# Feed-forward of a perceiver layer on eight cores: GpSimd's order around the variance's root, and normalisation and output in column halves

## The chip, the cores and the metric

The kernel runs on the 8 cores of one Trainium2 chip. Each core computes one of 8 batch entries with a copy of all the weights, and the cores do not talk to each other. The metric is the device time of the slowest core, in microseconds (us). The engines of a core are named as in the profile: PE is TensorE, DVE is VectorE, ACT is ScalarE, POOL is GpSimd, SP is the engine that issues the transfers.

## The reference

For each batch entry, x is 128 tokens of 512 columns. Three parts follow each other, each on the sum of what came before: cross-attention to a context, segment attention, and a mixture-of-experts attention with a feed-forward behind it. The last one is what the change touches:

```
def _ln(x, g, b):
    m = jnp.mean(x, -1, keepdims=True)
    v = jnp.mean(jnp.square(x - m), -1, keepdims=True)
    return (x - m) * jax.lax.rsqrt(v + EPS) * g + b
...
    src2 = _moe_attn(src, Wq, Wk, Wv, Wo, Wsel_v, Wsel_o)
    src = src + src2
    src = _ln(src, ln1_g, ln1_b)
    src2 = jax.nn.relu(src @ W1 + b1) @ W2 + b2
    src = src + src2
    return _ln(src, ln2_g, ln2_b)
```

Here `src` is (128, 512), `W1` is (512, 2048) and `W2` is (2048, 512), all float32. The layer's output is x plus this.

## The kernel before

The 128 tokens are the 128 partitions throughout. The weights from segment attention on come as a stream of 48 pieces of 512 x 512 float32 (1 MB each). A piece is kept as float32 and used whole, or split into a bf16 high part and a bf16 low part, so that a product takes three bf16 matmuls (`split_product`, lines 53 to 55: high x high, high x low, low x high). ScalarE makes the high parts (`WeightStream.high`, line 204: a cast of 128x2048), and either VectorE or GpSimd makes the low part, the piece minus its high part (`WeightStream.low`, line 216: one `tensor_tensor` of 128x2048 with both inputs in SBUF). Which of the two does it is a table in `WeightStream`; of the four pieces of W1, w1 0 to w1 3, only w1 1, the second, is GpSimd's.

Every engine runs its instructions in the order in which they are written, waiting on semaphores. The order is written out by hand. The blocks of the mixture of experts (`expert_attention`) and of the feed-forward (`feed_forward`) follow each other on each engine without a barrier.

At the end of the mixture of experts, VectorE adds the last two column halves of the output product to `x_norm` (called `y` in the feed-forward) and takes their statistics (`add_half`). Then the feed-forward begins:

- VectorE runs `Norm.affine`: it aggregates the statistics (line 132), adds EPS (line 133), subtracts the mean and multiplies by the gain (line 126, `scalar_tensor_tensor`, both tensor inputs in SBUF), waits for the root, and multiplies by it and adds the offset (line 128, the same form, 512 columns).
- GpSimd's `Norm.root` (line 113) raises the variance to the power -1/2, a 128x1 `tensor_tensor`. It waits for VectorE's line 133.
- TensorE first runs 11 products that only keep its clock up (`keep_clock`, line 63), waits for the normalised `y`, transposes its four blocks (`turn`, line 264), runs 5 more of the clock-keeping products, and then the 4 x 48 matmuls with W1 (line 53 to 55), then W2.
- Between them ScalarE copies the transposed halves out as bf16 (line 1405) and VectorE makes their low parts (line 1427), a half of 256 columns at a time. Both work on PSUM and SBUF.

Behind that VectorE makes the low parts of w1 2, w1 3 and w2 2. At the end the second normalisation runs the same `affine` into `x`, and SP writes the 128x512 result to memory in one transfer.

On GpSimd, `expert_attention` ends with `stream.low(pool, "pool", len(stream.split))`, which makes all the low parts that are its own, w1 1's as the last. The block of `feed_forward` holds only the two roots.

Of the kernel before, what the change touches and what calls it, by code (L numbers as in the profile page):

```python
# [13 lines left out]
P = 128  # L14
# [68 lines left out]
def halves(x):  # L83

    return [x[:, i * D // 2:(i + 1) * D // 2] for i in range(2)]
# [16 lines left out]
class Norm:  # L102
# [19 lines left out]

    def affine(self, dve, link, out, x, gain, offset):

        self.variance(link)
        link.now(self.nc.vector.scalar_tensor_tensor(x, x, self.mean_var[:, 0:1], gain, ALU.subtract, ALU.mult))
        dve.wait_ge(self.rstd_ready, self.n)
        return self.nc.vector.scalar_tensor_tensor(out, x, self.mean_var[:, 1:2], offset, ALU.mult, ALU.add)

# [131 lines left out]
def turn(nc, out, x, identity):  # L261

    for c in range(x.shape[1] // P):
        ins = nc.tensor.transpose(out[:, c * P:(c + 1) * P], x[:, c * P:(c + 1) * P], identity)  # L264
    return ins
# [795 lines left out]
def expert_attention(nc, block, sem_of, residual, earlier, x, x_norm, identity, power, stream, wsel, wsel_in, cos, sin, x_stats, y_stats):  # L1061
# [5 lines left out]
    with ExitStack() as ctx:  # L1067
# [36 lines left out]
        by_pe = Steps(sem("by_pe"), pe_names)  # L1104
# [7 lines left out]
        norm = Norm(nc, sem, power, stats[:], mean_var[:])  # L1112
# [14 lines left out]
        @block.gpsimd  # L1127
        def _(pool):
            pool.wait_ge(*residual)
            for e in range(E):  # L1130
                nc.gpsimd.memset(order[:, e:e + 1], float(E - e)).then_inc(order_ready, 1)
            norm.root(pool)
            pool.wait_ge(*by_dve.after("rotated1"))
            stream.low(pool, "pool", len(stream.split))

# [196 lines left out]
def feed_forward(nc, block, sem_of, residual, earlier, x, y, identity, power, stream, rows, b1, rows_in, out_dram, y_stats):  # L1332

    FT = F // P
    NP = F // D
    COLS = [slice(i * D // 2, (i + 1) * D // 2) for i in range(2)]
    with ExitStack() as ctx:
# [3 lines left out]
        def sem(name):  # L1341
            return sem_of(f"ff_{name}")
# [4 lines left out]
        bank = [ctx.enter_context(nc.psum_tensor(f"ff_bank{i}", [P, D], F32)) for i in range(6)]  # L1347
        by_pe = Steps(sem("by_pe"), ["yT"] + [f"h{i}" for i in range(NP)] + ["y0", "y1"])
        by_act = Steps(sem("by_act"), ["yT0", "yT1"] + [f"h{i}" for i in range(NP)])
# [4 lines left out]
        @block.sync  # L1354
        def _(sp):
            sp.wait_ge(ended, 1)
            sp.dma_start(out_dram, x).then_inc(stored, 16)
            sp.wait_ge(stored, 16)

# [3 lines left out]
        def half_bank(i):  # L1363
            return bank[5 * i][:, 0:2 * P].rearrange("p (c k) -> p c k", c=2)

        @block.gpsimd
        def _(pool):
            norm.root(pool, 1)
            norm.root(pool, 2)

        @block.tensor
        def _(pe):
            idle = stream.some(pe, "w1", 0)
            keep_clock(nc, bank[1], idle, 11)
            pe.wait_ge(normed, 1)
            turn(nc, bank[0], y[:, 0:2 * P], identity[:])
            turn(nc, bank[5], y[:, 2 * P:4 * P], identity[:]).then_inc(*by_pe.step("yT"))
            keep_clock(nc, bank[1], idle, 5)
# [22 lines left out]
        def _(act):  # L1401
            stream.high(act, stream.index("w1", NP - 1) + 1, released)
            act.wait_ge(*by_pe.after("yT"))
            for i in range(2):
                nc.scalar.copy(yT[:, 0, 2 * i:2 * i + 2, :], half_bank(i)).then_inc(*by_act.step(f"yT{i}"))
            act.wait_ge(rows_in, 96)
            for i in range(UNSPLIT):
                act.wait_ge(*by_pe.after(f"h{i}"))
                for k in range(D // P):
                    f = DC * i + k  # L1410
# [8 lines left out]
        def _(dve):  # L1419
# [3 lines left out]
            norm.stats = y_stats  # L1423
            norm.affine(dve, link, y, y, rows["ln1_g"][:], rows["ln1_b"][:]).then_inc(normed, 1)
            for i in range(2):
# [14 lines left out]

            dve.wait_ge(normed, 1)
            link.now(nc.vector.tensor_tensor(y, y, rows["b2"][:], ALU.add))
# [5 lines left out]
            norm.stats = half_stats[:]  # L1448
            norm.affine(dve, link, x, y, rows["ln2_g"][:], x).then_inc(ended, 1)

# [101 lines left out]
```

## Time and profile before

| what | value |
|---|---|
| median of 3 runs | 368.8 us (367.85 to 389.45) |
| profiled execution, its own time | 368.41 us |
| its span on the slowest core (core 6) | 366.6 us |
| spans of the 8 cores | 359.3 to 366.6 us |
| granted clock of TensorE, mean of core 6 | 0.948 |
| busy share of the span: PE, DVE, ACT, POOL | 91%, 65%, 55%, 50% |

The profile shows one execution. Its span runs from the first to the last instruction of a core, and 1.8 us of the time lie outside it. Busy shares are means over the whole kernel; the change lies in the last 35 us, so that these are what is to be read. A granted clock of 1.00 is 2.4 GHz and one of 0.50 is 1.2 GHz. "Idle before" in square brackets is the time in which the engine had nothing to run, with what ended it.

### The profile page before, as it was taken

What the parts mean: (1) busy time and instruction counts of PE and PEld (TensorE: products, weight loads), DVE (VectorE), ACT (ScalarE), POOL (GpSimd) and SP (SyncE); (2) the same over time, 40 slices, a digit from 0 to 9 for tenths busy, and PEclk for the clock granted to TensorE, in tenths of its full rate; (3) what the DMA queues carried; (4) which work ended last, traced back from release to release, by engine and by line L of the source; (5) the groups of instructions that cost most, each with busy time, mean ns of one, the idle gap of its engine ahead of it and who ended that gap; (6) DMA issues with size and microseconds to landing.
All of it is one profiled execution on the core that took longest, in us unless ns stands there. A gap on an engine that the chain in (4) does not pass through costs nothing.

```text
span 366.6 us, 7438 instructions; the slowest of 8 cores (359.3 to 366.6 us)
## 1 busy us (share of the span) xinstructions
PE 334.3 (91%) x2972; PEld 231.4 (63%) x2994; DVE 237.6 (65%) x400; ACT 200.7 (55%) x309; POOL 182.3 (50%) x118
## 2 busy tenths in 40 slices
PE   8795779999999998886899989999999997997993
PEld 8572735896697587664696744654555554555982
DVE  0754675565666667856304469656988999677753
ACT  2543246766767775786143332752776776673600
POOL 6217005554565654544126800980499999765001
PEclk9998889999999999968588999999999999999997
DMA  6999331310330034998299999997999999920000
GB/s 151 288 289 204 93 71 45 89 45 17 79 96 9 22 96 116 198 255 259 88 277 338 341 338 341 342 311 232 291 337 333 343 348 333 358 106 1 3 2 29
DMA packets 17220, 68.89 MB, mean 188 GB/s; under 512 B 4684, under 2 KB 4876, under 8 KB 10786
## 3 DMA queue, kind: packets, MB, share of 16 engines
q1 hardware_dynamic: 16658, 68.13, 60.9%
q8 instruction: 24, 0.39, 0.5%
q0 software_dynamic: 528, 0.28, 0.3%
q14 instruction: 10, 0.08, 0.1%
HBM read 61.37 MB, written 0.26 MB: 168 GB/s over the span
## 4 chain that ended last, share of the span: by engine, by line
PE 36%; DVE 6%; POOL 4%; issue 2%; ACT 2%; DVEq 0%
PE ma_psV L244 6%; PE sa_bank L244 4%; POOL halves L216 4%; DVE halves L216 3%; PE ma_psY L53 3%; PE ma_psY L54 2%; PE ma_psY L55 2%; PE ma_quad L264 2%; PE ff_bank L244 2%; PE ma_psV L54 2%; PE ma_psV L55 2%; PE ma_psV L53 2%; PE ff_bank L53 2%; PE ff_bank L54 1%; PE ff_bank L55 1%
## 5 line engine op out<-in xcount | busy, mean ns | idle before, releaser
L630 POOL TENSOR_TENSOR xa_pT<-xa_probs,xa_pT 128x512 bf16<-128x512 f32 x55 | 64.2, 1168 | 71.2 <-ACT xa_pT L771 71.2
L216 POOL TENSOR_TENSOR halves<-raw,halves 128x2048 bf16<-128x2048 f32 x13 | 63.5, 4895 | 32.5 <-ACT halves L204 32.5
L204 ACT CAST halves<-raw 128x2048 bf16<-128x2048 f32 x25 | 47.5, 1903 | 16.9 <-PE ma_psV L55 9.5
L817 DVE TENSOR_REDUCE xa_row_max<-xa_psS 128x1 f32<-128x512 f32 x64 | 43.0, 687 | 20.1 <-PE xa_psS L656 20.1
L769 ACT ACTIVATE xa_probs<-xa_psT 128x512 f32<-128x512 f32 x64 | 38.0, 597 | 29.9 <-PE xa_psT L668 28.8
L53 PE MATMUL xa_psP<-halves,context 128*128 128x128 bf16 x256 | 45.9, 223 | 0.0
L54 PE MATMUL xa_psP<-halves,context 128*128 128x128 bf16 x256 | 45.7, 223 | 0.0
L55 PE MATMUL xa_psP<-halves,context 128*128 128x128 bf16 x256 | 45.7, 223 | 0.0
L216 POOL TENSOR_TENSOR halves<-context,halves 128x2048 bf16<-128x2048 f32 x7 | 34.1, 4889 | 22.2 <-DVE ma_pT L1284 18.0
L771 ACT ACTIVATE xa_pT<-xa_psT 128x512 bf16<-128x512 f32 x60 | 35.6, 593 | 0.0
L216 DVE TENSOR_TENSOR halves<-raw,halves 128x2048 bf16<-128x2048 f32 x12 | 32.4, 2702 | 1.6 <-ACT halves L204 1.6
L684 PEld LDWEIGHTS xa_psO<-xa_v_parts,xa_pT 128*128 128x128 bf16 x512 | 22.2, 100 | 13.7 <-DVE xa_o_tokens L853 3.5
L684 PE MATMUL xa_psO<-xa_v_parts,xa_pT 128*128 128x65 bf16 (+1 forms) x512 | 25.5, 190 | 4.4 <-DVE xa_pT L831 1.9
L656 PE MATMUL xa_psS<-xa_k_lanes,xa_q_lanes 97*128 97x512 bf16 x64 | 24.1, 384 | 5.8 <-DMA xa_k_lanes<-xa_k_hi 3.0
L54 PE MATMUL xa_psP<-context,halves 128*128 128x512 bf16 x64 | 25.3, 395 | 3.0 <-DVE context L811 2.5
L54 PEld LDWEIGHTS xa_psP<-halves,context 128*128 128x128 bf16 x256 | 25.6, 100 | 1.1 <-issue 0.2
L668 PE MATMUL xa_psT<-xa_q_lanes,xa_k_lanes 99*128 99x128 bf16 x256 | 26.0, 226 | 0.0
L53 PEld LDWEIGHTS xa_psP<-halves,context 128*128 128x128 bf16 x256 | 25.6, 100 | 0.2
L55 PEld LDWEIGHTS xa_psP<-halves,context 128*128 128x128 bf16 x256 | 25.5, 100 | 0.0
L55 PE MATMUL xa_psP<-context,halves 128*128 128x512 bf16 x64 | 25.2, 394 | 0.0
L53 PE MATMUL xa_psP<-context,halves 128*128 128x512 bf16 x53 | 21.3, 402 | 3.7 <-DVE xa_v_parts L845 3.7
L53 PE MATMUL ma_psY<-halves,ma_gatedT 128*128 128x512 bf16 x60 | 22.8, 380 | 2.0 <-DVE ma_gatedT L1322 1.9
(252 smaller groups left out, 751.6 us busy)
## 6 DMA issues: line engine op xcount, KB each, us to landing
raw<-in_stream SPq DMA_DIRECT2D x32, 1024.0 KB, 15.4
context<-in_stream SPq DMA_DIRECT2D x16, 1024.0 KB, 15.9
xa_k_lanes<-xa_k_hi SPq DMA_DIRECT2D x64, 64.0 KB, 2.0
xa_k_lanes<-in_ctx SPq DMA_DIRECT2D x4, 512.0 KB, 9.6
xa_v_parts<-in_ctx SPq DMA_DIRECT2D x4, 512.0 KB, 16.6
xa_k_lanes<-xa_k_lo SPq DMA_DIRECT2D x32, 64.0 KB, 2.0
xa_wqo<-in_xattn_wq SPq DMA_DIRECT2D x1, 1024.0 KB, 13.4
xa_wqo<-in_xattn_wo SPq DMA_DIRECT2D x1, 1024.0 KB, 7.3
```

The costliest lines, as they stand in the source:

```text
L53: nc.tensor.matmul(out, left_hi[c], right_hi[c], start=(first and c == 0), stop=False)
L54: nc.tensor.matmul(out, left_hi[c], right_lo[c], start=False, stop=False)
L55: ins = nc.tensor.matmul(out, left_lo[c], right_hi[c], start=False, stop=(last and c == n - 1))
L204: (self.nc.scalar.copy(hi, raw) if by == "act" else self.nc.gpsimd.tensor_scalar(hi, raw, 1.0, None, ALU.mult)).then_inc(self.high_done, 1)
L216: engine.tensor_tensor(lo, self.raw[i % self.slots], hi, ALU.subtract).then_inc(self.low_done[by], 1)
L244: ins = nc.tensor.matmul(out, left[c], right[c], start=(first and c == 0), stop=(last and c == len(left) - 1))
L630: nc.gpsimd.tensor_tensor(block_of(1, k), probs[:, k, :], block_of(0, k), ALU.subtract).then_inc(s.sem_low["pool"], 1)
L668: ins = nc.tensor.matmul(out[:, i * P:(i + 1) * P], k_lanes[0:LANES, a % (2 * HG), kt * P:(kt + 1) * P], q_lanes[0:LANES, a, :], start=Tru ...
L684: ins = nc.tensor.matmul(to, left, right, start=(first and m == 0), stop=(last and m == 1))
L769: ins = nc.scalar.activation(probs[:, k, :], src, ACT.Exp, scale=DH ** -0.5)
L771: ins = nc.scalar.activation(block_of(0, k), src, ACT.Exp, scale=DH ** -0.5)
L817: nc.vector.tensor_reduce(row_max[:, a % 2, k:k + 1], src, AX.X, ALU.max).then_inc(s.sem_drained["S", "dve"], 1)
```

## The change

On GpSimd the low part of w1 1 moves out of the block of `expert_attention` into that of `feed_forward`, between the two roots: `stream.low` stops ahead of w1 1 in the first block, and the rest is called behind `norm.root(pool, 1)`.

`affine` now runs its last instruction as two, for columns 0 to 255 and 256 to 511, each adding 1 to a semaphore. In the first normalisation TensorE waits for each half, transposes its two blocks and signals ScalarE; ScalarE waits for each half where it waited for all four blocks. In the second normalisation SP sends each half of the output in a transfer of its own, and waits for both at the end.

```diff
--- before.py
+++ after.py
@@ -120,12 +120,13 @@
         dve.wait_ge(self.rstd_ready, self.n)
         return self.nc.vector.tensor_scalar(out, x, self.mean_var[:, 0:1], self.mean_var[:, 1:2], ALU.subtract, ALU.mult)
 
-    def affine(self, dve, link, out, x, gain, offset):
+    def affine(self, dve, link, out, x, gain, offset, done):
 
         self.variance(link)
         link.now(self.nc.vector.scalar_tensor_tensor(x, x, self.mean_var[:, 0:1], gain, ALU.subtract, ALU.mult))
         dve.wait_ge(self.rstd_ready, self.n)
-        return self.nc.vector.scalar_tensor_tensor(out, x, self.mean_var[:, 1:2], offset, ALU.mult, ALU.add)
+        for out, x, offset in zip(halves(out), halves(x), halves(offset)):
+            self.nc.vector.scalar_tensor_tensor(out, x, self.mean_var[:, 1:2], offset, ALU.mult, ALU.add).then_inc(done, 1)
 
     def variance(self, link):
 
@@ -1131,7 +1132,7 @@
                 nc.gpsimd.memset(order[:, e:e + 1], float(E - e)).then_inc(order_ready, 1)
             norm.root(pool)
             pool.wait_ge(*by_dve.after("rotated1"))
-            stream.low(pool, "pool", len(stream.split))
+            stream.low(pool, "pool", stream.index("w1", 1))
 
         @block.tensor
         def _(pe):
@@ -1345,7 +1346,7 @@
         yT, hT, h_full = sb("yT", [P, 2, DC, P], HALF), sb("hT", [P, 2, FT, P], HALF), sb("h_full", [P, FT, P])
         UNSPLIT = sum(kind == "w2" for kind, _ in WHOLE)
         bank = [ctx.enter_context(nc.psum_tensor(f"ff_bank{i}", [P, D], F32)) for i in range(6)]
-        by_pe = Steps(sem("by_pe"), ["yT"] + [f"h{i}" for i in range(NP)] + ["y0", "y1"])
+        by_pe = Steps(sem("by_pe"), ["yT0", "yT1"] + [f"h{i}" for i in range(NP)] + ["y0", "y1"])
         by_act = Steps(sem("by_act"), ["yT0", "yT1"] + [f"h{i}" for i in range(NP)])
         by_dve = Steps(sem("by_dve"), ["yT0", "yT1"] + [f"{n}{i}" for i in range(UNSPLIT, NP) for n in ("full", "h")])
         normed, chain, stored, ended = (sem(n) for n in ("normed", "chain", "stored", "ended"))
@@ -1353,9 +1354,10 @@
 
         @block.sync
         def _(sp):
-            sp.wait_ge(ended, 1)
-            sp.dma_start(out_dram, x).then_inc(stored, 16)
-            sp.wait_ge(stored, 16)
+            for i, cols in enumerate(halves(x)):
+                sp.wait_ge(ended, i + 1)
+                sp.dma_start(halves(out_dram)[i], cols).then_inc(stored, 16)
+            sp.wait_ge(stored, 32)
 
         def released(kind, n):
             return by_pe.after(f"h{n}") if kind == "w1" else earlier(kind, n)
@@ -1366,15 +1368,16 @@
         @block.gpsimd
         def _(pool):
             norm.root(pool, 1)
+            stream.low(pool, "pool", len(stream.split))
             norm.root(pool, 2)
 
         @block.tensor
         def _(pe):
             idle = stream.some(pe, "w1", 0)
             keep_clock(nc, bank[1], idle, 11)
-            pe.wait_ge(normed, 1)
-            turn(nc, bank[0], y[:, 0:2 * P], identity[:])
-            turn(nc, bank[5], y[:, 2 * P:4 * P], identity[:]).then_inc(*by_pe.step("yT"))
+            for i in range(2):
+                pe.wait_ge(normed, i + 1)
+                turn(nc, bank[5 * i], halves(y)[i], identity[:]).then_inc(*by_pe.step(f"yT{i}"))
             keep_clock(nc, bank[1], idle, 5)
             pe.wait_ge(*by_dve.after("yT1"))
             for i in range(NP):
@@ -1400,8 +1403,8 @@
         @block.scalar
         def _(act):
             stream.high(act, stream.index("w1", NP - 1) + 1, released)
-            act.wait_ge(*by_pe.after("yT"))
             for i in range(2):
+                act.wait_ge(*by_pe.after(f"yT{i}"))
                 nc.scalar.copy(yT[:, 0, 2 * i:2 * i + 2, :], half_bank(i)).then_inc(*by_act.step(f"yT{i}"))
             act.wait_ge(rows_in, 96)
             for i in range(UNSPLIT):
@@ -1421,7 +1424,7 @@
             dve.wait_ge(rows_in, 96)
             dve.wait_ge(*residual)
             norm.stats = y_stats
-            norm.affine(dve, link, y, y, rows["ln1_g"][:], rows["ln1_b"][:]).then_inc(normed, 1)
+            norm.affine(dve, link, y, y, rows["ln1_g"][:], rows["ln1_b"][:], normed)
             for i in range(2):
                 dve.wait_ge(*by_act.after(f"yT{i}"))
                 nc.vector.tensor_tensor(yT[:, 1, 2 * i:2 * i + 2, :], half_bank(i), yT[:, 0, 2 * i:2 * i + 2, :], ALU.subtract).then_inc(*by_dve.step(f"yT{i}"))
@@ -1438,7 +1441,7 @@
                 nc.vector.tensor_tensor(hT[:, 1, cols, :], h_full[:, cols, :], hT[:, 0, cols, :], ALU.subtract).then_inc(*by_dve.step(f"h{i}"))
                 stream.low(dve, "dve", stream.index("w2", NP - 1) + 1)
 
-            dve.wait_ge(normed, 1)
+            dve.wait_ge(normed, 2)
             link.now(nc.vector.tensor_tensor(y, y, rows["b2"][:], ALU.add))
             link.now(nc.vector.tensor_tensor(x, x, rows["ln2_b"][:], ALU.add))
             for i, cols in enumerate(COLS):
@@ -1446,7 +1449,7 @@
                 link.now(nc.vector.tensor_tensor(y[:, cols], y[:, cols], bank[(0, 5)[i]][:, cols], ALU.add))
                 link.now(nc.vector.bn_stats(half_stats[:, 6 * i:6 * i + 6], y[:, cols]))
             norm.stats = half_stats[:]
-            norm.affine(dve, link, x, y, rows["ln2_g"][:], x).then_inc(ended, 1)
+            norm.affine(dve, link, x, y, rows["ln2_g"][:], x, ended)
 
 
 SLOTS = 13
```

On GpSimd, before, from the last low parts of the mixture of experts to the end of the program (`halves` are the pieces' high and low parts, `context` and `raw` the float32 pieces; w1 1 is the last row of line 216):

```order
L216 TENSOR_TENSOR halves<-raw,halves 128x2048 [waits high_done] x4
L216 TENSOR_TENSOR halves<-context,halves 128x2048 [waits high_done] x2
L1366 UNCONDITIONAL_BRANCH
L113 TENSOR_TENSOR ff_mean_var<-ff_mean_var,power 128x1 [waits ff_var_ready] x2
L1458 UNCONDITIONAL_BRANCH
```

The same place now:

```order
L217 TENSOR_TENSOR halves<-raw,halves 128x2048 [waits high_done] x4
L217 TENSOR_TENSOR halves<-context,halves 128x2048 [waits high_done]
L1368 UNCONDITIONAL_BRANCH
L113 TENSOR_TENSOR ff_mean_var<-ff_mean_var,power 128x1 [waits ff_var_ready]
L217 TENSOR_TENSOR halves<-context,halves 128x2048 [waits high_done]
L113 TENSOR_TENSOR ff_mean_var<-ff_mean_var,power 128x1 [waits ff_var_ready]
L1461 UNCONDITIONAL_BRANCH
```

One low part of 128x2048 has moved from ahead of the first root to right behind it.

On VectorE, before, from the first normalisation to the low parts of w1 2 and the pieces after it (`ff_yT` is the transposed `y`):

```order
L132 BN_AGGR ff_mean_var<-y_stats 128x2 [waits ma_by_dve,rows_in]
L133 TENSOR_SCALAR ff_mean_var<-ff_mean_var 128x1 [waits ff_chain]
L126 SCALAR_TENSOR_TENSOR x_norm<-x_norm,ff_mean_var,ln_g 128x512
L128 SCALAR_TENSOR_TENSOR x_norm<-x_norm,ff_mean_var,ln_b 128x512 [waits ff_rstd_ready,ff_chain]
L1427 TENSOR_TENSOR ff_yT<-ff_bank,ff_yT 128x256 [waits ff_by_act] x2
L216 TENSOR_TENSOR halves<-context,halves 128x2048 [waits high_done]
```

The same place now:

```order
L133 BN_AGGR ff_mean_var<-y_stats 128x2 [waits ma_by_dve,rows_in]
L134 TENSOR_SCALAR ff_mean_var<-ff_mean_var 128x1 [waits ff_chain]
L126 SCALAR_TENSOR_TENSOR x_norm<-x_norm,ff_mean_var,ln_g 128x512
L129 SCALAR_TENSOR_TENSOR x_norm<-x_norm,ff_mean_var,ln_b 128x256 [waits ff_rstd_ready,ff_chain]
L129 SCALAR_TENSOR_TENSOR x_norm<-x_norm,ff_mean_var,ln_b 128x256
L1430 TENSOR_TENSOR ff_yT<-ff_bank,ff_yT 128x256 [waits ff_by_act] x2
L217 TENSOR_TENSOR halves<-context,halves 128x2048 [waits high_done]
```

The instruction of 512 columns behind the root has become two of 256; nothing changed places.

## Rows read from the trace of the kernel before

**Rows 1.** The page, busy time and share of TensorE over the span, with its instructions.
```profile
PE 334.3 (91%) x2972; PEld 231.4 (63%) x2994; DVE 237.6 (65%) x400; ACT 200.7 (55%) x309; POOL 182.3 (50%) x118
```
**Rows 2.** Chain of waits, 325 to 338 us: start, duration, engine, tile, line.
```profile
328.86 4.98 POOL halves L216
333.84 0.97 POOL ff_mean_var L113
...
334.90 0.76 DVE x_norm L128
...
335.71 0.67 PE ff_bank L264 x4
...
336.40 0.38 ACT ff_yT L1405
...
336.81 0.77 DVE ff_yT L1427 x2
...
337.62 0.23 PE ff_bank L53
```
**Rows 3.** Timeline of VectorE, 332 to 340 us: start, duration, line, operation, operands.
```profile
332.98 1.41 DVE L126 SCALAR_TENSOR_TENSOR x_norm<-x_norm,ff_mean_var,ln_g 128x512 f32<-128x512 f32 x1
...
337.48 2.28 DVE L216 TENSOR_TENSOR halves<-context,halves 128x2048 bf16<-128x2048 f32 x1
```
**Rows 4.** Timelines of VectorE and GpSimd, 361 to 365 us (the second normalisation).
```profile
362.06 0.74 DVE L126 SCALAR_TENSOR_TENSOR x_norm<-x_norm,ff_mean_var,ln_g 128x512 f32<-128x512 f32 x1
363.31 0.75 DVE L128 SCALAR_TENSOR_TENSOR x_tokens<-x_norm,ff_mean_var,x_tokens 128x512 f32<-128x512 f32 x1 [0.51 <-POOL ff_mean_var L113]
...
362.22 0.99 POOL L113 TENSOR_TENSOR ff_mean_var<-ff_mean_var,power 128x1 f32<-128x1 f32 x1 [27.42 <-DVE ff_mean_var L133]
```
**Rows 5.** Timeline of TensorE, 331 to 338 us: the clock-keeping products.
```profile
331.62 2.32 PE L63 MATMUL ff_bank<-halves 128*128 128x512 bf16 x10
...
336.20 1.24 PE L63 MATMUL ff_bank<-halves 128*128 128x512 bf16 x5
```
**Rows 6.** Timelines of VectorE and GpSimd, 259 to 273 us (mixture of experts).
```profile
264.56 2.28 DVE L216 TENSOR_TENSOR halves<-raw,halves 128x2048 bf16<-128x2048 f32 x1
...
268.08 0.68 DVE L1322 TENSOR_TENSOR ma_gatedT<-ma_quad,ma_gatedT 128x512 bf16<-128x512 f32 x1
...
270.34 2.58 DVE L216 TENSOR_TENSOR halves<-raw,halves 128x2048 bf16<-128x2048 f32 x1
...
260.38 4.09 POOL L216 TENSOR_TENSOR halves<-raw,halves 128x2048 bf16<-128x2048 f32 x1 [14.73 <-ACT halves L204]
265.81 4.97 POOL L216 TENSOR_TENSOR halves<-raw,halves 128x2048 bf16<-128x2048 f32 x1 [1.34 <-ACT halves L204]
```
**Rows 7.** Timeline of GpSimd, 179 to 182 us: a root with an instruction behind it.
```profile
179.92 0.57 POOL L113 TENSOR_TENSOR sa_mean_var<-sa_mean_var,power 128x1 f32<-128x1 f32 x1 [9.33 <-DVE sa_mean_var L133]
180.45 0.52 POOL L920 MEMSET sa_v<- 128x512 f32 x1
```
**Rows 8.** TensorE by stretch (length, busy, matmuls, granted clock, DMA), then its timeline.
```profile
28.30:32.00 3.70, 0.00 (x0) 0.95 0.89 186
32.10:34.90 2.80, 2.80 (x7) 0.50 0.89 223
...
337.70:348.20 10.50, 10.50 (x190) 1.00 0.01 2
...
32.02 0.61 PE L53 MATMUL xa_psP<-context,halves 128*128 128x512 bf16 x1 [3.73 <-DVE xa_v_parts L845]
...
34.98 0.42 PE L54 MATMUL xa_psP<-context,halves 128*128 128x512 bf16 x1
```
**Rows 9.** The page, DMA issues: queue, count, KB each, us to landing.
```profile
xa_q_lanes<-xa_q_hi SPq DMA_DIRECT2D x8, 16.0 KB, 1.8
...
out_x<-x_tokens SPq DMA_DIRECT2D x1, 256.0 KB, 2.0
```

## The prediction

> **What bounds the kernel now.** First the page: PE is busy for 91% of the span [rows 1], so TensorE's work is nearly the whole time, and what is to be looked for at the end are its gaps. The chain of waits shows the only large one there [rows 2]: the reader is to see that from 328.86 to 337.62 us the chain isn't on PE. GpSimd finishes the low part of w1 1 (to 333.84), then the root (to 334.81); VectorE multiplies and adds (334.90 to 335.66), PE transposes (335.71), ScalarE copies (336.40), VectorE makes the low parts of yT (336.81), and PE starts on W1 at 337.62. From there its 190 recorded W1 matmuls fill 10.50 of 10.50 us [rows 8], so any shift of 337.62 is a shift of the end. Then the timelines, for who holds up whom. VectorE's first line 126 took 1.41 us, while GpSimd's low part was running [rows 3]; the same instruction at the end took 0.74 us [rows 4].
>
> **The change, step by step.** Up to 332.98 us nothing changes; the low part taken out ran beside VectorE work on PSUM and one SBUF input, which GpSimd's low parts don't lengthen: 0.68 us at 268.08, inside one [rows 6].
>
> *1. The root comes earlier.* With GpSimd idle, line 126 again starts at 332.98 [rows 3], and the first root should do what the second does: start 0.16 us after line 126 (362.06 to 362.22) and take 0.99 us [rows 4]. It runs from 333.14 to 334.13 and not to 334.81 [rows 2]: a gain of 0.68 us.
>
> *2. The low part of w1 1 starts at once.* Its high part is ready (the low part started at 328.86 before [rows 2]), so nothing holds it but the root. A GpSimd instruction behind a root starts about 0.04 us before the root's recorded end: 179.92 + 0.57 = 180.49, next one 180.45 [rows 7]. So it starts at 334.09 and, alone, takes 4.09 us [rows 6]: to 338.18.
>
> *3. The first half of line 128 comes just too late.* Line 128 started 0.09 us after the root's recorded end (334.81 to 334.90 [rows 2]), so its first half is issued at 334.22, 0.13 us behind GpSimd. Both read two inputs from SBUF, and then the rows show one waiting for the other entirely. GpSimd's low part from 265.81 to 270.78 met VectorE's from 270.34 [rows 6]: that ended at 272.92 and took 2.58 us, 2.28 us being its length alone [rows 3], so it ran as if started at 270.64, 0.14 us before GpSimd's recorded end. Line 126 [rows 3] ended at 334.39; minus 0.74 that is 333.65, 0.19 us before the low part's end at 333.84. The other way round too: the GpSimd part from 265.81 started inside VectorE's (264.56 to 266.84) and took 4.97 and not 4.09 us [rows 6]. I take 0.17: the first half runs from 338.18 - 0.17 = 338.01. The trace has no such instruction of 256 columns; between half of 0.75 us [rows 4] and all of it, I take 0.48, since line 1427's 256 columns take about 0.42 (0.77 for two that overlap slightly [rows 2]) and this form is some 0.06 slower. The first half ends at 338.49, the second some 0.41 later at 338.90, where before all of it ended at 335.66.
>
> What each side of that race would give decides the sign, and no row shows GpSimd ahead of VectorE by as little as 0.13 us; the nearest is the root, which loses from 0.16 us behind [rows 4]. The Trainium skill (SBUF — State Buffer, "Who interferes with whom") states that a VectorE instruction with two SBUF inputs contends with a GpSimd instruction that reads SBUF, and that whoever issues first keeps the port for the whole instruction, however small the lead. By that rule GpSimd's lead is enough and the change costs what the sum below gives; without the rule, an instruction that begins with overhead could still lose the port to one issued a tenth later, and the low part would wait instead.
>
> Should VectorE's first half slip in, little changes: the low part, already waiting, takes over when that half ends at 334.70 and ends 3.94 us later (4.97 us less the 1.03 of waiting, 265.81 to 266.84 [rows 6]), at 338.64; the second half then ends near 338.95, and PE needs both.
>
> *4. The halves shorten what follows.* From VectorE's end to PE's start it took 337.62 - 335.66 = 1.96 us [rows 2]. With the first half's transposes and copy out of the way, there remain behind the second half: issue 0.05, two transposes 0.44 (four occupy 0.67), copy 0.38, low part 0.42 and three hand-overs of 0.03: 1.38 us, to 340.28. The five clock-keeping products stand between: the second pair is issued from 338.95, takes 0.25, and they occupy PE for five times 0.215 ((1.24 - 0.38)/4 [rows 5]), 1.08 us, also to 340.28. So 0.58 us are saved here, and no more, because the two come out level. PE starts on W1 at 340.28 and not at 337.62: **+2.66 us**.
>
> *5. The clock.* PE ends its first clock-keeping products at 333.94 [rows 5] and now has nothing until 338.54: 4.6 us, where it was 1.77. At 32.02 us PE came back from 3.73 us of idling to a granted clock of 0.50, 1.2 GHz [rows 8], and took 2.96 us for 7 matmuls of 512 columns that take 1.51 at 2.4 GHz (7 x 0.215 [rows 5]): 1.45 us lost. I take **+1.5 us**, since 4.6 us is beyond 3.73. Bounds: 0, as after the 1.77 us, where it held 1.00 [rows 8], and 3.0, twice that row, if 1.2 GHz lasts twice as long.
>
> *6. The output in halves.* VectorE ends 0.13 us later (0.48 + 0.41 for 0.75), the last transfer being issued at 364.22 for 364.09. A 256 KB transfer lands after 2.0 us and a 16 KB one after 1.8 [rows 9], so half the size saves 0.1 or so, and SP issues the first under the second half. **+0.05 us**; between -0.1 (all of the 0.2 saved) and +0.35, if the second waits for the first.
>
> No cost elsewhere. The low part ends at 338.18, and W1's second piece is needed at 340.28 + 48 x 0.055 [rows 8] = 342.9; that cover is 4.7 us. VectorE makes w1 2's low part 2.66 us later, but PE needs it later by as much. The second root has nothing queued before it.
>
> Sum: 2.66 + 1.5 + 0.05 = 4.2 us on the profiled execution's 368.41, or 372.6; the median of the runs is 0.4 us above that execution, so 373.0 by it. I forecast **372.8 us**, 1.1% slower. About 2%, 7 us, is what a measurement of this kernel can tell from no change.
>
> **The rivals.**
>
> *The clock holds.* Steps 1 to 4 as above, but PE stays at 2.4 GHz: 368.8 + 2.7 = 371.5, or 371.1 on the profiled execution; 371.3. For it: before 337.62 the clock held through 1.77 us. Against: the 3.73 us.
>
> *1.2 GHz lasts longer.* The gap is deep enough for two stretches, and then the five clock-keeping products (1.08 us) take double and W1's first pieces too: 368.6 + 2.7 + 3.0 = 374.3. For it: from step 5, a fall before PE returns costs in both places.
>
> *The order does what it is written for: faster.* Decided by those 0.13 us and by whether the low part can get in between the two halves: if GpSimd asks for the port only after both halves are issued, they run at 334.22 and 334.63 and end by 335.11, PE starts 1.38 us later at 336.49, 1.13 us earlier than before, and the low part, ending at about 338.9, is still ahead of the need at 339.1. That gives 368.8 - 1.1 = 367.7. For it: part of GpSimd's time may be start-up ahead of its first read; held-up GpSimd parts run 0.15 us shorter behind VectorE (3.94 for 4.09), as if 0.15 us of it were that. Against: a start-up of 0.5 us would be needed for both halves.
>
> *The change has no effect:* ruled out by the order, in which the low part is behind the root; only a late high part could hold it back, and that is there 4 us before.
>
> **How the numbers follow.** GpSimd's low part first and the clock falls: 0.55, 372.8 us. Clock holds: 0.22, 371.3. Longer at 1.2 GHz: 0.12, 374.3. Faster: 0.08, 367.7. Something outside these, mostly slower: 0.03. The predicted time is the first's. The range is 370.9 to 375.3: it takes in the first three with step 6's bounds and leaves 0.11 outside. Over 2% slower begins at 376.2, which needs both of the long clock and a bad step 6 or more: 0.03. Over 2% faster would take 7 us out of a 8.8 us gap: 0.01. Within 2%: 0.96.
>
> **What the next profile would show.** Right: the root from 333.1 to 334.1; the low part starting inside its last tenth; the first half of line 129 lasting 4.2 to 4.3 us, the second 0.4 to 0.5; PE idle for 4.6 us; W1 from 340.3 (up to 341.4 at 1.2 GHz); a granted clock of 0.50 for some 3 us behind. Wrong: a first half under 1 us, with the low part lasting 4.5 us or more. If the first is short and the second long, step 3's race went the other way and the time stays. A granted clock of 1.00 throughout takes step 5 out.

## The result, and the profile after

The changed kernel is slower by 1.3%, less than 2% but clear of no difference: ratio to the kernel before 1.0133, with a 95% interval of 1.0093 to 1.0174, medians of 6 runs each 373.25 and 368.56 us. The ratio leaves out one run of each kernel, in a slower state of the chip, that was some 20 us longer. The forecast was 372.8 us with a range of 370.9 to 375.3. The profiled execution took 370.32 us (before 368.41). These two can't be compared directly, because the stages ahead of the change end at different times from one execution and core to the next: VectorE's EPS line (133, now 134), which adds EPS to the variance, starts anywhere from 325.5 to 332.9 us on the eight cores before and from 321.6 to 330.9 now. So all that follows counts from the start of that line on the core shown, which takes this spread out. On core 6 before:

```profile
332.90 0.15 DVE L133 TENSOR_SCALAR ff_mean_var<-ff_mean_var 128x1 f32<-128x1 f32 x1
...
333.80 0.99 POOL L113 TENSOR_TENSOR ff_mean_var<-ff_mean_var,power 128x1 f32<-128x1 f32 x1
```

From 332.90 it took 4.72 us to TensorE's first W1 matmul (337.62 [rows 2]) and 33.7 us to the end of the span; on the other seven cores the two are 4.71 to 4.73 and 33.7 to 33.8 us.

First the timelines of VectorE and GpSimd on core 5 of the changed kernel, as [rows 3] and the first two of [rows 2].

```profile
330.90 0.15 DVE L134 TENSOR_SCALAR ff_mean_var<-ff_mean_var 128x1 f32<-128x1 f32 x1
330.97 0.74 DVE L126 SCALAR_TENSOR_TENSOR x_norm<-x_norm,ff_mean_var,ln_g 128x512 f32<-128x512 f32 x1
332.22 4.20 DVE L129 SCALAR_TENSOR_TENSOR x_norm<-x_norm,ff_mean_var,ln_b 128x256 f32<-128x256 f32 x1 [0.51 <-POOL ff_mean_var L113]
...
331.13 0.99 POOL L113 TENSOR_TENSOR ff_mean_var<-ff_mean_var,power 128x1 f32<-128x1 f32 x1 [6.70 <-DVE ff_mean_var L134]
332.10 4.04 POOL L217 TENSOR_TENSOR halves<-context,halves 128x2048 bf16<-128x2048 f32 x1
```

The summary of line 129 has the two halves apart (count, duration in ns of the shortest, median and longest, first and last start):

```profile
L129 DVE SCALAR_TENSOR_TENSOR x_norm<-x_norm,ff_mean_var,ln_b x2: 472/2338/4204, 332.2 to 336.4; 128x256 f32<-128x256 f32 x2
```

The root now starts 0.23 us behind the EPS line, where it had waited 0.90. The low part is issued at 332.10, 0.12 us ahead of VectorE's first half. That half lasts 4.20 us for work that takes the second 0.47.

Then TensorE's timeline, as [rows 5].

```profile
329.83 2.11 PE L63 MATMUL ff_bank<-halves 128*128 128x512 bf16 x9
336.48 1.11 PE L265 MATMUL ff_bank<-identity,x_norm 128*128 128x128 f32 x4 [4.55 <-DVE x_norm L129]
337.39 2.34 PE L63 MATMUL ff_bank<-halves 128*128 128x512 bf16 x5
339.53 0.31 PE L53 MATMUL ff_bank<-ff_yT,halves 128*128 128x128 bf16 x1
```

Its granted clock by stretch, as [rows 8] (length, busy time and matmuls, granted clock, DMA share, GB/s):

```profile
332.00:336.40 4.40, 0.00 (x0) 0.99 0.00 2
336.50:339.70 3.20, 3.20 (x11) 0.50 0.00 0
339.80:350.00 10.20, 10.20 (x186) 1.00 0.01 2
```

TensorE idles for 4.55 us where it was 1.77, comes back at 1.2 GHz, and runs the five clock-keeping products in 2.34 us for 1.24 [rows 5]. W1 starts 8.63 us behind the EPS line for 4.72, and the span ends 368.5 - 330.9 = 37.6 us behind it for 33.7. On other cores the low clock lasts longer. On core 1, the EPS line and TensorE's first W1 matmul in its timelines:

```profile
321.62 0.15 DVE L134 TENSOR_SCALAR ff_mean_var<-ff_mean_var 128x1 f32<-128x1 f32 x1
...
330.24 0.31 PE L53 MATMUL ff_bank<-ff_yT,halves 128*128 128x128 bf16 x1
```

and the stretch at the low clock:

```profile
326.30:333.10 6.80, 5.91 (x37) 0.51 0.00 0
```

There W1 starts 8.62 us behind the EPS line too, but its first matmuls run at half speed, and the span (360.5 us) ends 38.9 us behind. Core 4 shows the same. On cores 2 and 6 the clock was at 1.2 GHz as long, but fell earlier, 2.4 us before TensorE had work again (on core 2 at 332.87), so that less work ran under it. The stretch on core 2, whose span ends 38.1 us behind its EPS line:

```profile
330.50:337.20 6.70, 4.33 (x22) 0.50 0.00 0
```

The other four cores are like core 5 and end 37.6 to 37.8 us behind. The eight cores lose 3.9 to 5.1 us against the kernel before, 4.35 on average; the 4.9 us of the runs' ratio (3.4 to 6.4 by its interval) lie in that range.

VectorE's last halves:

```profile
365.30 0.88 DVE L129 SCALAR_TENSOR_TENSOR x_tokens<-x_norm,ff_mean_var,x_tokens 128x256 f32<-128x256 f32 x2 [0.51 <-POOL ff_mean_var L113]
```

and the row on the output among the transfers, as the second of [rows 9] (count, size of one, us from issue to landing):

```profile
out_x<-x_tokens SPq DMA_DIRECT2D x2, 128.0 KB, 1.8
```

VectorE ends 0.13 us later (0.88 for 0.75 [rows 4]), and a transfer of half the size lands 0.2 us sooner.

### The profile page after: what moved, and what is told of

It is laid out like the page before. It is cut to its first block, busy times and chain, and to the rows that moved or that the text cites. A ratio compares the mean times of both kernels' runs of the same rounds, so it can differ in the third digit from the quotient of the medians.

```text
span 368.5 us, 7463 instructions; the slowest of 8 cores (360.5 to 368.5 us)
## 1 busy us (share of the span) xinstructions
PE 334.4 (91%) x2994; PEld 228.4 (62%) x2994; DVE 240.9 (65%) x402; ACT 200.4 (54%) x309; POOL 181.2 (49%) x118
## 4 chain that ended last, share of the span: by engine, by line
PE 38%; DVE 7%; POOL 3%; issue 2%; ACT 1%; DVEq 0%
PE ma_psV L245 6%; PE sa_bank L245 4%; DVE halves L217 3%; PE ma_psY L53 3%; PE ma_psY L54 3%; PE ma_psY L55 3%; PE ma_quad L265 2%; POOL halves L217 2%; PE ff_bank L245 2%; PE ma_psV L53 2%; PE ma_psV L55 2%; PE ma_psV L54 2%; PE ff_bank L53 1%; PE ff_bank L55 1%; PE ff_bank L54 1%
## 5 line engine op out<-in xcount | busy, mean ns | idle before, releaser
L53 PE MATMUL xa_psP<-halves,context 128*128 128x128 bf16 x256 | 44.4, 219 | 0.0
L55 PE MATMUL xa_psP<-halves,context 128*128 128x128 bf16 x256 | 44.3, 219 | 0.0
L54 PE MATMUL xa_psP<-halves,context 128*128 128x128 bf16 x256 | 44.3, 219 | 0.0
L217 POOL TENSOR_TENSOR halves<-context,halves 128x2048 bf16<-128x2048 f32 x7 | 33.1, 4753 | 19.7 <-DVE ma_pT L1285 18.0
L53 PE MATMUL xa_psP<-context,halves 128*128 128x512 bf16 x64 | 25.8, 403 | 4.6 <-DVE context L812 2.5
L54 PE MATMUL xa_psP<-context,halves 128*128 128x512 bf16 x64 | 26.0, 406 | 0.0
L55 PE MATMUL xa_psP<-context,halves 128*128 128x512 bf16 x64 | 26.0, 406 | 0.0
L54 PEld LDWEIGHTS xa_psP<-halves,context 128*128 128x128 bf16 x256 | 25.1, 98 | 1.2 <-issue 0.3
L53 PEld LDWEIGHTS xa_psP<-halves,context 128*128 128x128 bf16 x256 | 25.1, 98 | 0.4 <-issue 0.3
L55 PEld LDWEIGHTS xa_psP<-halves,context 128*128 128x128 bf16 x256 | 25.0, 98 | 0.0
L669 PEld LDWEIGHTS xa_psT<-xa_q_lanes,xa_k_lanes 99*128 99x128 bf16 x256 | 19.4, 100 | 8.7 <-issue 2.8
```

Of the source, the lines that this page charges most:

```text
L53: nc.tensor.matmul(out, left_hi[c], right_hi[c], start=(first and c == 0), stop=False)
L54: nc.tensor.matmul(out, left_hi[c], right_lo[c], start=False, stop=False)
L55: ins = nc.tensor.matmul(out, left_lo[c], right_hi[c], start=False, stop=(last and c == n - 1))
L217: engine.tensor_tensor(lo, self.raw[i % self.slots], hi, ALU.subtract).then_inc(self.low_done[by], 1)
L669: ins = nc.tensor.matmul(out[:, i * P:(i + 1) * P], k_lanes[0:LANES, a % (2 * HG), kt * P:(kt + 1) * P], q_lanes[0:LANES, a, :], start=Tru ...
```

## The experiments

The theory was that of the prediction: GpSimd's low part and VectorE's instructions with two inputs in SBUF shut each other out for a whole instruction (what one of them then keeps from the other is called the port), issue order decides, and the idle TensorE then loses its clock. The rivals: the halves cost the time, the clock costs nothing, or the hold has another cause. The kernels are gathered in a table at the end of this section.

**1. The low part behind both halves.**

```diff
             norm.root(pool, 1)
+            pool.wait_ge(normed, 2)
             stream.low(pool, "pool", len(stream.split))
```

> The changed kernel, but GpSimd waits for both halves of the normalisation before it starts the low part of w1 1. Theory (the low part, issued a tenth of a microsecond ahead of VectorE's first half, holds the SBUF read port for its whole length): both halves last about 0.47 us each, TensorE starts on W1 3.6 us after VectorE's line 134 starts (4.72 before the change, 8.4 to 8.6 with it), the clock stays at 1.00, and the time is 1.1 us below the kernel before: ratio 0.997. The low part then ends about when TensorE wants w1 1, so 0.2 us may be lost there. Rival (the halves themselves, their extra wait and the second transfer cost the time): it stays above 371 us, ratio over 1.007.

Measured: ratio 0.9967 (0.9925 to 1.001). VectorE, GpSimd and TensorE on core 3, whose EPS line starts at 331.89:

```profile
333.22 0.88 DVE L129 SCALAR_TENSOR_TENSOR x_norm<-x_norm,ff_mean_var,ln_b 128x256 f32<-128x256 f32 x2 [0.51 <-POOL ff_mean_var L113]
335.38 5.03 DVE L217 TENSOR_TENSOR halves<-context,halves 128x2048 bf16<-128x2048 f32 x1
...
334.18 4.08 POOL L217 TENSOR_TENSOR halves<-context,halves 128x2048 bf16<-128x2048 f32 x1 [1.06 <-DVE x_norm L129]
...
335.52 0.23 PE L53 MATMUL ff_bank<-ff_yT,halves 128*128 128x128 bf16 x1
```

Both halves together take 0.88 us. The hold hasn't gone: it has moved to VectorE's low part of w1 2, 5.03 us for 2.28, which nobody waits for. W1 starts at 3.63 us. TensorE waits 0.1 us for the low part of w1 1, of the 0.2 that were expected. One wait turns a loss of 3.9 us or more into a gain of 1.1 by the trace; by the runs' times there is no measurable difference from the kernel before, but the kernel is clearly faster than the changed one.

**2. The halves alone.** GpSimd's order is that of before:

```diff
-            stream.low(pool, "pool", stream.index("w1", 1))
+            stream.low(pool, "pool", len(stream.split))
...
             norm.root(pool, 1)
-            stream.low(pool, "pool", len(stream.split))
             norm.root(pool, 2)
```

> The changed kernel with GpSimd's order of before: the low part of w1 1 ahead of the first root; the column halves and the two output transfers stay. Theory (port): the halves alone save 0.6 us, with TensorE on W1 4.1 us after line 134 instead of 4.72: about 368.0 us, ratio 0.998. Rival (the halves cost the time): over 371 us, ratio over 1.007.

Measured: ratio 0.9992 (0.9948 to 1.0035). On core 3 the EPS line starts at 330.42, and:

```profile
332.41 0.88 DVE L129 SCALAR_TENSOR_TENSOR x_norm<-x_norm,ff_mean_var,ln_b 128x256 f32<-128x256 f32 x2 [0.51 <-POOL ff_mean_var L113]
...
334.71 0.23 PE L53 MATMUL ff_bank<-ff_yT,halves 128*128 128x128 bf16 x1
```

The halves don't cost the time. W1 starts at 4.29 us, 0.43 earlier; the expected 0.6 had left out that two halves end 0.13 us later than one instruction. By the runs' times, this gain isn't shown.

**3. The order alone**, on the kernel before, with the low part moved as in the change and no halves.

```diff
-            stream.low(pool, "pool", len(stream.split))
+            stream.low(pool, "pool", stream.index("w1", 1))
...
             norm.root(pool, 1)
+            stream.low(pool, "pool", len(stream.split))
             norm.root(pool, 2)
```

> The kernel before with only GpSimd's order changed: the low part of w1 1 behind the first root; no halves. Theory (port): the one instruction of 512 columns behind the root lasts about 4.5 us, TensorE starts on W1 8.8 to 9.0 us after line 133 starts, with a granted clock of 0.50 around it, and the time is about 0.4 us above that of the changed kernel: 373.5 us, ratio 1.014. Rival (the halves cost the time): ratio 1.00. If VectorE won the port here: 368.1 us.

Measured: ratio 1.0153 (1.0081 to 1.0225). VectorE and TensorE on core 7 (EPS line at 334.45):

```profile
335.78 4.47 DVE L128 SCALAR_TENSOR_TENSOR x_norm<-x_norm,ff_mean_var,ln_b 128x512 f32<-128x512 f32 x1 [0.51 <-POOL ff_mean_var L113]
...
343.34 0.29 PE L53 MATMUL ff_bank<-ff_yT,halves 128*128 128x128 bf16 x1
```

All of the loss is in the order. W1 starts at 8.89 us, 0.26 later than with the halves.

**4. TensorE kept busy meanwhile.**

```diff
-            keep_clock(nc, bank[1], idle, 11)
+            keep_clock(nc, bank[1], idle, 30)
```

> The changed kernel with 30 clock-keeping products in place of 11 ahead of the first transposes, so that TensorE is not idle while VectorE is held. Theory (2.66 us are the port's and the rest is a clock that falls while TensorE idles): the first half still lasts 4.2 us, the granted clock stays at 1.00, TensorE starts on W1 7.3 to 7.5 us after line 134 instead of 8.4 to 8.6, and the time lies 2.6 us above the kernel before, 371.2 us, ratio 1.007; 1.2 to 2.3 us below the changed kernel. Rival (the clock costs nothing, all of it is the port): ratio 1.013 as with the changed kernel.

Measured: ratio 1.0055 (1.0009 to 1.01). VectorE and TensorE on core 0 (EPS line at 332.83):

```profile
334.15 4.61 DVE L129 SCALAR_TENSOR_TENSOR x_norm<-x_norm,ff_mean_var,ln_b 128x256 f32<-128x256 f32 x2 [0.51 <-POOL ff_mean_var L113]
...
331.33 6.64 PE L63 MATMUL ff_bank<-halves 128*128 128x512 bf16 x30
338.43 0.83 PE L265 MATMUL ff_bank<-identity,x_norm 128*128 128x128 f32 x4 [0.46 <-DVE x_norm L129]
339.10 1.24 PE L63 MATMUL ff_bank<-halves 128*128 128x512 bf16 x5
...
340.18 0.23 PE L53 MATMUL ff_bank<-ff_yT,halves 128*128 128x128 bf16 x1
```

TensorE's clock in the stretch from the transposes into W1:

```profile
338.40:341.40 3.00, 2.97 (x31) 1.00 0.00 0
```

The hold is as long as before, the clock stays at 2.4 GHz, and W1 starts at 7.35 us. That is the share of the port and the halves together, 2.63 us of 3.9. Here all eight cores end 36.2 to 36.3 us behind the EPS line. So the rest of the changed kernel, 1.3 us on core 5 and 2.6 on core 1, is the clock's. This separation is the traces': by the runs' times the ratio is lower than the changed kernel's 1.0133, but the two intervals just touch.

**5. One input from PSUM.** ScalarE copies the offset row into a PSUM bank that is free then; GpSimd's order and the halves are the change's.

```diff
+        if offset_in is not None:
+            dve.wait_ge(offset_in, 1)
...
+            act.wait_ge(rows_in, 96)
+            act.wait_ge(*residual)
+            nc.scalar.copy(bank[2][:], rows["ln1_b"][:]).then_inc(offset_in, 1)
...
-            norm.affine(dve, link, y, y, rows["ln1_g"][:], rows["ln1_b"][:], normed)
+            norm.affine(dve, link, y, y, rows["ln1_g"][:], bank[2][:], normed, offset_in)
```

> The changed kernel, with the offset row of the first normalisation copied to PSUM by ScalarE while VectorE waits for the root, so that the two halves behind the root read one input from SBUF and one from PSUM. Theory (the hold comes only from two SBUF inputs against GpSimd's read): GpSimd's low part still starts just ahead of them and takes 4.05 us, yet the halves last about 0.5 us each, TensorE starts on W1 3.6 to 3.8 us after VectorE's EPS line starts, the clock stays at 1.00, and the time is 1.1 us below the kernel before: ratio 0.997. Instead VectorE's low part of w1 2 is held until GpSimd ends, 1.7 us or so, which nobody waits for. Rival (a GpSimd instruction of this kind holds up whatever VectorE issues, or it is the root's semaphore that arrives late): the first half lasts 4.2 us as in the changed kernel, ratio 1.013.

Measured: ratio 0.9975 (0.9942 to 1.0008). VectorE, GpSimd and TensorE on core 6 (EPS line at 334.04):

```profile
335.40 0.87 DVE L131 SCALAR_TENSOR_TENSOR x_norm<-x_norm,ff_mean_var,ff_bank 128x256 f32<-128x256 f32 x2 [0.54 <-POOL ff_mean_var L113]
337.54 3.92 DVE L219 TENSOR_TENSOR halves<-context,halves 128x2048 bf16<-128x2048 f32 x1
...
335.24 4.07 POOL L219 TENSOR_TENSOR halves<-context,halves 128x2048 bf16<-128x2048 f32 x1
...
337.69 0.23 PE L53 MATMUL ff_bank<-ff_yT,halves 128*128 128x128 bf16 x1
```

The low part is issued 0.16 us ahead and runs throughout, and both halves finish in 0.87 us beside it. The same operation is held or not by where its second input lies. This is the sharpest of the tests: GpSimd's order and work and the root's semaphore are as they were, and what is added is a copy on ScalarE and a wait on VectorE for it, which delays the halves by 0.03 us.

**6. The low part in four instructions**, each of 512 columns.

```diff
-                engine.tensor_tensor(lo, self.raw[i % self.slots], hi, ALU.subtract).then_inc(self.low_done[by], 1)
+                parts = [slice(j * PIECE // 4, (j + 1) * PIECE // 4) for j in range(4)] if self.order[i] == ("w1", 1) else [slice(0, PIECE)]
+                for cols in parts:
+                    ins = engine.tensor_tensor(lo[:, cols], self.raw[i % self.slots][:, cols], hi[:, cols], ALU.subtract)
+                ins.then_inc(self.low_done[by], 1)
```

> The changed kernel with GpSimd's low part of w1 1 written as four instructions of 512 columns. Theory (the port is kept for one instruction, and a waiting engine gets it when that ends): the first half lasts about 1.3 us, then GpSimd's second part goes between, the second half ends about 4.0 us after the EPS line starts, TensorE starts on W1 at 5.4 us and not at 8.6, the clock holds: 0.6 us above the kernel before, ratio 1.001. Rival (GpSimd keeps the port as long as it has work queued, or the low part as a whole is what VectorE waits for): the first half lasts 4 us or more, ratio 1.013 or above.

Measured: ratio 1.0011 (0.9977 to 1.0044). Core 7, EPS line at 332.01; first the summary of the two halves, then the timelines of GpSimd and TensorE:

```profile
L129 DVE SCALAR_TENSOR_TENSOR x_norm<-x_norm,ff_mean_var,ln_b x2: 1299/1335/1371, 333.3 to 334.6; 128x256 f32<-128x256 f32 x2
```

```profile
333.21 4.85 POOL L219 TENSOR_TENSOR halves<-context,halves 128x512 bf16<-128x512 f32 x4
...
337.35 0.23 PE L53 MATMUL ff_bank<-ff_yT,halves 128*128 128x128 bf16 x1
```

Each half waits for one part, 1.30 and 1.37 us, so the two engines take turns, and W1 starts at 5.34 us. Work queued on GpSimd doesn't keep the port.

The clock, expected to hold, held on seven of the eight cores. On core 4 it fell just behind the second transposes. TensorE there, and its clock:

```profile
331.62 0.44 PE L268 MATMUL ff_bank<-identity,x_norm 128*128 128x128 f32 x2 [1.64 <-DVE x_norm L129]
332.92 0.44 PE L268 MATMUL ff_bank<-identity,x_norm 128*128 128x128 f32 x2 [0.86 <-DVE x_norm L129]
...
333.60:336.80 3.20, 3.20 (x21) 0.50 0.00 0
```

W1 starts at 6.06 us on that core, and its span ends 35.9 us behind the EPS line, 1.6 later than on the others, which had idled for the same 1.64 and 0.86 us. So a shorter gap than the kernel before's single 1.77 us doesn't make the clock safe. What decided it on this core is open.

**7 and 8. Who comes first.** A memset between the root and the low part delays the latter, by 0.25 us (one of 128x256) or by 0.10 us (three of 128x1).

```diff
             norm.root(pool, 1)
+            nc.gpsimd.memset(pad[:], 0.0)
             stream.low(pool, "pool", len(stream.split))
```

> The changed kernel with a memset of 128x256 on GpSimd between the root and the low part, so that the low part is issued about 0.1 us behind VectorE's first half instead of 0.12 ahead. Theory (issue order decides, and the waiting one takes the port between two instructions): the first half lasts 0.5 us, the low part about 4.3, and the second half is held instead, 4.2 to 4.4 us; TensorE starts on W1 8.5 to 8.8 us after the EPS line, about as in the changed kernel. Rival (the order is rescued as soon as VectorE is first): both halves last 0.5 us and TensorE starts at 3.6 us, 368 us. Rival (a memset holds VectorE as well): the first half lasts longer than 0.5 us.

> The changed kernel with three memsets of 128x1 on GpSimd between the root and the low part, which delay the low part by about 0.1 us, so that it leads VectorE's first half by 0.02 us or less. If the port goes by the recorded start alone, the first half is still held, 4.2 to 4.3 us. If GpSimd has a start-up of its own ahead of its first read that VectorE doesn't have, the first half lasts 0.5 us and the second is held, 4.3 us. In both cases TensorE starts on W1 8.4 to 8.8 us after the EPS line.

For these two there are profiles only, and no ratio. First the one of 0.25 us (core 1, EPS line at 332.26), the summary of line 129 and then GpSimd's timeline:

```profile
L129 DVE SCALAR_TENSOR_TENSOR x_norm<-x_norm,ff_mean_var,ln_b x2: 485/2382/4280, 333.6 to 334.0; 128x256 f32<-128x256 f32 x2
```

```profile
333.43 0.30 POOL L1372 MEMSET ff_pad<- 128x256 f32 x1
333.70 4.27 POOL L217 TENSOR_TENSOR halves<-context,halves 128x2048 bf16<-128x2048 f32 x1
```

The second half starts 0.4 us after the first, so the short one, 485 ns, is the first; the second takes 4.28 us. VectorE being first saves only the instruction that is running: GpSimd, already waiting, goes next. W1 starts at 8.67 us there. Now the one of 0.10 us (core 0, EPS line at 330.64):

```profile
L129 DVE SCALAR_TENSOR_TENSOR x_norm<-x_norm,ff_mean_var,ln_b x2: 473/2392/4310, 332.0 to 336.2; 128x256 f32<-128x256 f32 x2
```

```profile
331.81 0.16 POOL L1373 MEMSET ff_pad<- 128x1 f32 x3
331.94 4.04 POOL L217 TENSOR_TENSOR halves<-context,halves 128x2048 bf16<-128x2048 f32 x1
```

Here the starts lie 4.2 us apart, so the first half is the long one, 4.31 us, though it was issued at 331.96, only 0.02 us behind the low part. So GpSimd has no start-up that exceeds VectorE's by more than these 0.02 us and would lose it the port.

**9. The gains in PSUM too**, for both normalisations, which also frees the roots of line 126.

```diff
+            nc.scalar.copy(bank[0][:], rows["ln1_g"][:]).then_inc(gain_in, 1)
...
+            nc.scalar.copy(bank[1][:], rows["ln2_g"][:]).then_inc(gain_in, 1)
...
-            norm.affine(dve, link, y, y, rows["ln1_g"][:], rows["ln1_b"][:], normed)
+            dve.wait_ge(gain_in, 1)
+            norm.affine(dve, link, y, y, bank[0][:], bank[2][:], normed, offset_in)
...
-            norm.affine(dve, link, x, y, rows["ln2_g"][:], x, ended)
+            dve.wait_ge(gain_in, 2)
+            norm.affine(dve, link, x, y, bank[1][:], x, ended)
```

> Built on the kernel with the offset in PSUM: ScalarE also copies the gains of both normalisations to PSUM, ahead of their use, so that line 126 no longer reads two inputs from SBUF. Theory (the root lasts 0.99 us only because line 126 holds GpSimd's read port; alone a root takes 0.57): both roots last 0.57 us, TensorE starts on W1 at 3.2 us after the EPS line starts instead of 3.64, and from that line to the end of the span it takes 31.6 us (33.65 in the kernel before, 32.5 with only the offset in PSUM). That is 2.0 us below the kernel before: ratio 0.9945, 366.3 us where before is 368.3. Rival (the root waits for something else, such as line 126's write of the same tile's neighbour): the roots stay at 0.99 us and the time is that of the kernel with only the offset in PSUM, ratio 0.9975.

Measured: ratio 0.9974 (0.9932 to 1.0016). Core 1, EPS line at 331.80:

```profile
331.87 0.74 DVE L126 SCALAR_TENSOR_TENSOR x_norm<-x_norm,ff_mean_var,ff_bank 128x512 f32<-128x512 f32 x1
...
332.03 0.55 POOL L113 TENSOR_TENSOR ff_mean_var<-ff_mean_var,power 128x1 f32<-128x1 f32 x1 [6.69 <-DVE ff_mean_var L136]
332.55 4.07 POOL L219 TENSOR_TENSOR halves<-context,halves 128x2048 bf16<-128x2048 f32 x1
...
335.00 0.23 PE L53 MATMUL ff_bank<-ff_yT,halves 128*128 128x128 bf16 x1
```

The root takes 0.55 and not 0.99 us beside a line 126 that is as long as ever, W1 starts at 3.20 us, and the end comes 31.7 us behind the EPS line, 2.0 before that of the kernel before. So the mechanism is shown in the trace. The runs' times don't show the 0.9945 that was expected; it lies inside the interval, and so does no difference.

The first two columns hold for the core shown above. Where the clock held, the other cores differ from it by 0.1 us at most; where it fell, the range of the ends over the eight cores is given.

| kernel | W1 starts after the EPS line, us | span ends after it, us | ratio (95%) |
|---|---|---|---|
| before | 4.72 | 33.7 | 1 |
| the change | 8.63 (8.36 on core 0) | 37.6 to 38.9 | 1.0133 (1.0093 to 1.0174) |
| 1 low part behind both halves | 3.63 | 32.6 | 0.9967 (0.9925 to 1.001) |
| 2 halves alone | 4.29 | 33.2 | 0.9992 (0.9948 to 1.0035) |
| 3 order alone | 8.89 | 37.8 to 38.4 | 1.0153 (1.0081 to 1.0225) |
| 4 TensorE kept busy | 7.35 | 36.3 | 1.0055 (1.0009 to 1.01) |
| 5 offset in PSUM | 3.65 | 32.6 | 0.9975 (0.9942 to 1.0008) |
| 6 low part in four | 5.34 (6.06 on core 4) | 34.2 to 34.3 (35.9 on core 4) | 1.0011 (0.9977 to 1.0044) |
| 7 low part 0.25 us later | 8.67 (8.22 on core 0) | 37.6 to 39.2 | |
| 8 low part 0.10 us later | 8.70 | 37.6 to 38.9 | |
| 9 gains in PSUM too | 3.20 | 31.7 | 0.9974 (0.9932 to 1.0016) |

## Why the prediction held, step by step

Its time, its sign and the mechanism of the hold held. The clock's term was mis-sized, and the end's had the wrong sign. The added-up forecast was 4.2 us; the cores lose 4.35 on average and the ratio says 4.9, with an interval of 3 us. That the median came within 0.5 us of the forecast is therefore partly luck.

- *Step 1, the root.* Forecast 0.68 us earlier; measured 0.90 - 0.23 = 0.67.
- *Steps 2 and 3, the race.* Forecast: the low part ahead by 0.13 us, the first half held for 4.2 to 4.3 us, ending at 5.59 us behind the EPS line. Measured: ahead by 0.12, held for 4.20, ending at 5.52. The forecast gave 0.08 to an order that would rescue itself because GpSimd might have a start-up ahead of its first read. Kernel 8 shows none that a lead of 0.02 us wouldn't cover, and kernel 7 that even VectorE's coming first would have changed nothing, as the prediction's aside on the half that slips in had it. The Trainium skill (SBUF — State Buffer, "Who interferes with whom") says that the first to issue keeps the port for the whole instruction; the traces agree down to a lead of 0.02 us. "However small the lead" is the prediction's own reading of that rule, and kernel 8 bears it out that far. The page also says that a VectorE instruction with at most one SBUF input doesn't contend, outside its 2-port modes; kernel 5 agrees, 0.87 us beside a running low part.
- *Step 4, what the halves save.* Forecast, with step 3, a start of W1 2.66 us later at full clock; kernel 4 measured 2.63. The halves save 0.43 us in kernel 2 counted to W1's start, their own 0.13 included, as 0.58 - 0.13 would have it.
- *Step 5, the clock: mis-sized.* Forecast +1.5 us, bounds 0 and 3.0. Against kernel 4's 36.2 to 36.3 us on every core, the changed kernel's cores end 1.3 to 2.6 us later, 1.8 on average. The sum took the fall to begin with TensorE's return and to last as in the one row that it was read from. Four of the eight cores (0, 3, 5 and 7) did about that, the clock standing at 0.50 for 3.2 to 3.3 us, and this cost 1.3 to 1.6 us. On the other four (1, 2, 4 and 6) the clock fell 1.0 to 2.4 us before TensorE came back and stood at 0.50 for 6.6 us or more, which cost 1.9 to 2.6 us. That is how the third case has it, which was given 0.12 and priced at 3.0. What decides between the two on a core is open. Filling TensorE's idle time gave all of it back.
- *Step 6, the end: the wrong sign, and small.* Forecast +0.05 us. From the second line 126 to the end of the span the changed kernel's cores take 4.44 us on average, for 4.57 before. So the halved output gains about 0.1: VectorE's 0.13 more against 0.2 less for the smaller transfer.
- *No cost elsewhere.* Held: the low part of w1 1 ended at 336.14 (332.10 + 4.04), 3.4 us before TensorE began even the first piece of W1 (339.53).

Sum on core 5: 2.63 + 1.3 - 0.1 = 3.8 us of the 3.9 measured.

## What to carry to other kernels

Before an operation of GpSimd is put beside VectorE work on the critical path, look which instruction VectorE issues next after the same event, and count its SBUF inputs. In the changed kernel and in each variant that left them so, the low part queued directly behind GpSimd's own signal was issued 0.12 to 0.16 us before VectorE's answer to that signal, on all eight cores; where both its inputs and VectorE's lay in SBUF, GpSimd won every time. Let it wait for the short ones, cut it into pieces, or put one input into PSUM; and where a hold leaves TensorE idle for microseconds, count the clock as a second cost, separate from the wait, and as a range, since it differs from core to core.

## What the runs showed of the hardware that was not expected

- A lead of 0.02 us of GpSimd over VectorE is enough to make an instruction of 0.47 us last 4.31 us (kernel 8).
- Between two back-to-back instructions of one engine, the engine that waits is served first: VectorE's second half lost to a waiting GpSimd (kernel 7), and GpSimd's four parts alternated with VectorE (kernel 6).
- The 128x1 root is itself held by line 126, 0.99 us for 0.55, in the kernel before too; with the gain in PSUM both run at once (kernel 9).
- The same hold of 4.2 us, with the same 4.5 us of idling, cost from 1.3 us of clock on one core to 2.6 us on another in one execution: on three cores TensorE's clock fell as it came back, on one 0.7 us later, and on four 1.0 to 2.4 us before.
- The clock held on all eight cores after one gap of 1.77 us (before), and fell on one of eight after gaps of 1.64 and 0.86 us (kernel 6).
